# Exact softmax path: one ScalarE activation per head, with maxima and sums handled on VectorE

## The diff under test

In the exact path VectorE now keeps the maxima without sign, subtracts them from the scores of the head into `probs`, ScalarE exponentiates those four tiles in place in one activation, and VectorE sums them. The bias tile goes, and a semaphore for the sums comes.

```diff
--- before.py
+++ after.py
@@ -138,7 +138,6 @@
         x_probs_T = sb("x_probs_T", [P, T])
         x_msa = sb("x_msa", [P, NT, D])
         x_max = sb("x_max", [P, NT])
-        x_bias = sb("x_bias", [P, NT])
         x_den = sb("x_den", [P, NT])
         x_rden = sb("x_rden", [P, NT])
 
@@ -230,6 +229,7 @@
         s_x_scores = sem("exact_scores_ready")
         s_x_max = sem("exact_max_steps_done")
         s_x_probs = sem("exact_probs_ready")
+        s_x_den = sem("exact_den_done")
         s_x_turned = sem("exact_probs_turned")
         s_x_copied = sem("exact_probs_copied")
         s_x_pv = sem("exact_pv_done")
@@ -401,10 +401,7 @@
             with nc.body("act_exact", valid_engines=[mybir.EngineType.Activation]):
                 for e in range(H):
                     act.wait_ge(s_x_max, 2 * e + 2)
-                    for qt in range(NT):
-                        nc.scalar.activation(probs[:, qt, :], bank[:, XS + qt, :], ACT.Exp, scale=SCALE,
-                                             bias=x_bias[:, qt:qt + 1], accum_out=x_den[:, qt:qt + 1])\
-                            .then_inc(s_x_probs, 1)
+                    nc.scalar.activation(probs[:, 0:NT, :], probs[:, 0:NT, :], ACT.Exp, scale=SCALE).then_inc(s_x_probs, 1)
                 act.br("act_done")
             nc.switch_body("act_done", valid_engines=[mybir.EngineType.Activation])
 
@@ -594,7 +591,7 @@
                         mm = nc.tensor.matmul(bank[:, XS + qt, :], x_q[rows_of, tile(qt)], x_k[rows_of, :], start=True,
                                               stop=True)
                     mm.then_inc(s_x_scores, 1)
-                    pe.wait_ge(s_x_probs, NT * (e + 1))
+                    pe.wait_ge(s_x_probs, e + 1)
                     for qt in range(NT):
                         for kt in range(NT):
                             mm = nc.tensor.transpose(bank[:, XO, tile(kt)], probs[:, qt, tile(kt)], ident[:, :])
@@ -799,16 +796,20 @@
                         dve.wait_ge(s_x_k_ps, g + 1)
                         nc.vector.tensor_copy(x_k[:, :], bank[:, XJ + 1, :]).then_inc(s_x_qk, 1)
                     dve.wait_ge(s_x_scores, e + 1)
-                    nc.vector.tensor_reduce(x_max[:, :], bank[:, XS:XS + NT, :], AX_X, ALU.max, negate=True)\
+                    nc.vector.tensor_reduce(x_max[:, :], bank[:, XS:XS + NT, :], AX_X, ALU.max).then_inc(s_x_max, 1)
+                    dve.wait_ge(s_x_max, 2 * e + 1)
+                    nc.vector.tensor_tensor(probs[:, 0:NT, :], bank[:, XS:XS + NT, :],
+                                            x_max[:, :].unsqueeze(2).to_broadcast([P, NT, T]), ALU.subtract)\
                         .then_inc(s_x_max, 1)
-                    dve.wait_ge(s_x_max, 2 * e + 1)
-                    nc.vector.tensor_scalar(x_bias[:, :], x_max[:, :], SCALE, None, ALU.mult).then_inc(s_x_max, 1)
+                    dve.wait_ge(s_x_probs, e + 1)
+                    nc.vector.tensor_reduce(x_den[:, :], probs[:, 0:NT, :], AX_X, ALU.add).then_inc(s_x_den, 1)
                     for qt in range(NT):
                         dve.wait_ge(s_x_turned, NT * e + qt + 1)
                         if qt:
                             dve.wait_ge(s_x_pv, NT * e + qt)
                         nc.vector.tensor_copy(x_probs_T[:, :], bank[:, XO, :]).then_inc(s_x_copied, 1)
                     dve.wait_ge(s_x_pv, NT * (e + 1))
+                    dve.wait_ge(s_x_den, e + 1)
                     nc.vector.reciprocal(x_rden[:, :], x_den[:, :]).then_inc(s_x_rden, 1)
                     dve.wait_ge(s_x_rden, e + 1)
                     at = GH * DH * j + DH * g
```

## The computation

```python
xn = layernorm(z)
scores = einsum('bhqd,bhkd->bhqk', q, k) * scale      # q, k, v from layernorm(xn) * ln_w + ln_b
attn = softmax(scores, axis=-1)
msa = einsum('bhqk,bhkd->bhqd', attn, v)
out = z + (xn + msa_cat @ W_proj + b_proj) + sigmoid(xr @ W_r.T) * (relu(xk @ W_k.T) ** 2 @ W_v.T)
```

## The kernel as it stood

| | |
|---|---|
| median of 3 runs | 50.2 us (49.75 to 51.94) |
| the profiled execution's own time | 50.44 us |
| its span on the slowest core | 48.6 us, 889 instructions |
| spans of the 8 cores | 47.2 to 48.6 us |
| busy: PE, ACT, DVE, POOL | 40.6, 33.9, 27.2, 17.3 us |
| chain that ended last, by engine | ACT 45%, PE 27%, DMA 7%, issue 5%, DVE 4% |
| largest line of the chain | L383, the activation of the main path, 38% |

### One profiled run, no edit

The page is one execution under the profiler, slowest core; times in us unless marked ns, Lnnn a source line. Parts: engine busy times, 40 slices in busy tenths (PEclk is TensorE's granted clock), DMA queues, the critical chain, the costliest instruction groups (busy, mean ns, idle before and its releaser), DMA issues.

```text
span 48.6 us, 889 instructions; the slowest of 8 cores (47.2 to 48.6 us)
## 1 busy us (share of the span) xinstructions
PE 40.6 (84%) x330; PEld 18.3 (38%) x330; DVE 27.2 (56%) x79; ACT 33.9 (70%) x33; POOL 17.3 (36%) x28
## 2 busy tenths in 40 slices
PE   3999489968999999999999999989998997971000
PEld 3999157423822222422232272722222326640000
DVE  0034974798799995598998492073054008953000
ACT  3710034678999999999999999999989895040000
POOL 3975430599995999000000798200000000000000
PEclk9999999999999999999999999999999999999965
DMA  0462757000000000000000000000000000004100
GB/s 0 128 122 80 45 111 275 0 0 0 0 0 0 13 0 0 0 0 0 7 0 0 0 0 0 0 0 13 0 0 0 0 0 0 0 0 170 53 20 0
DMA packets 1014, 1.26 MB, mean 26 GB/s; under 512 B 112, under 2 KB 880, under 8 KB 1008
## 3 DMA queue, kind: packets, MB, share of 16 engines
q1 hardware_dynamic: 1008, 1.19, 10.0%
HBM read 0.93 MB, written 0.26 MB: 24 GB/s over the span
## 4 chain that ended last, share of the span: by engine, by line
ACT 45%; PE 27%; DMA 7%; issue 5%; DVE 4%; POOL 2%; SPq 1%; ACTq 0%; DVEq 0%
ACT probs L383 38%; PE bank L469 8%; DMA cols_z_sb<-cols_z 7%; PE bank L454 4%; ACT probs L392 3%; PE bank L484 2%; PE bank L537 2%; PE bank L534 2%; PE bank L478 2%; ACT probs L375 2%; PE bank L565 2%; POOL rstd L319 2%; PE bank L423 2%; ACT gate L387 1%; PE bank L529 1%
## 5 line engine op out<-in xcount | busy, mean ns | idle before, releaser
L383 ACT ACTIVATE probs<-bank 128x1536 f32<-128x1536 f32 (+3 forms) x21 | 25.9, 1356 | 0.5 <-PE bank L454 0.3
L469 PE MATMUL bank<-probs,v_sb 128*32 128x512 f32 (+1 forms) x128 | 16.0, 577 | 0.0
L454 PE MATMUL bank<-q_st,k_st 32*128 32x512 f16 (+1 forms) x60 | 7.9, 370 | 0.4 <-ACT probs L383 0.2
L454 PEld LDWEIGHTS bank<-q_st,k_st 32*128 32x128 f16 x60 | 2.1, 91 | 13.8 <-ACT probs L383 11.6
L654 DVE STREAM_TRANSPOSE o_T<-bank 128x512 f32<-128x512 f32 (+2 forms) x5 | 3.0, 601 | 7.4 <-PE bank L469 7.4
L519 PE MATMUL bank<-const-float32-0.0 128*128 128x128 f32 x22 | 5.0, 414 | 0.8 <-PEq L857 0.8
L519 PEld LDWEIGHTS bank<-const-float32-0.0 128*128 128x128 f32 x22 | 4.7, 321 | 0.7 <-issue 0.7
L469 PEld LDWEIGHTS bank<-probs,v_sb 128*32 128x32 f32 x128 | 2.6, 108 | 3.4 <-issue 3.3
L347 POOL TENSOR_TENSOR k_act<-k_relu 128x512 f32<-128x512 f32 x1 | 1.0, 1039 | 7.7 <-DVE k_relu L750 7.7
L365 ACT ACTIVATE zn_T<-bank,cols_z_sb 128x128 f32<-128x128 f32 x2 | 0.9, 458 | 3.5 <-PE bank L529 3.5
L336 POOL TENSOR_SCALAR xn<-cols_z_sb,mean_var,rstd 128x128 f32<-128x128 f32 x4 | 3.1, 787 | 0.0
(11 more groups left out here) (83 smaller groups left out, 54.3 us busy)
## 6 DMA issues: line engine op xcount, KB each, us to landing
w_sb<-w_rest SPq DMA_DIRECT2D x1, 384.0 KB, 3.6
out<-y_sb SPq DMA_DIRECT2D x1, 192.0 KB, 1.8
cols_z_sb<-cols_z SPq DMA_DIRECT2D x1, 136.0 KB, 2.4
cols_z_sb<-cols_z SPq DMA_DIRECT2D x1, 128.0 KB, 3.5
w_pair_sb<-w_first SPq DMA_DIRECT2D x1, 128.0 KB, 3.4
row_sb<-rows SPq DMA_DIRECT2D x1, 128.0 KB, 3.5
out<-y_sb SPq DMA_DIRECT2D x1, 64.0 KB, 1.6
```

The source lines that it names most:

```text
L383: nc.scalar.activation(probs[:, at:at + n, wide], bank[:, first:first + n, wide], ACT.Exp, scale=EXP_SCALE, bias=-SHIFT).then_inc(s_probs, 1)
L454: mm = nc.tensor.matmul(bank[:, first + i, wide], k_st[own, g, tile(kt)], q_st[own, g, wide], start=True, stop=True)
L469: mm = nc.tensor.matmul(bank[CW * j:CW * (j + 1), at, wide], v_sb[:, kt, GH * g + j, :], probs[:, slot(GH * u + j), wide], start=kt == 0, ...
```

## Measured

New time over old: 0.9472, so faster.

The changed kernel takes 48.32 us (median of 4 runs, 47.23 to 49.34) against 50.14 us (median of 4, 49.75 to 51.94). The ratio of the times is 0.9472, with a 95% interval of 0.9349 to 0.9594: 5.3% faster, though no changed instruction runs. The ratio leaves out executions in which cores were disturbed; two of the four of after were, which is why the ratio is lower than that of the medians, 0.964.

What follows compares the result with a forecast made beforehand. The prediction took the chain of waits to end with the flag at 44.47 us, followed by a 4.1 us tail without engine work. With nothing executed changed, 50.2 + 0 = 50.2 us; it forecast 50.1 us, range 49.7 to 50.7.

Steps and rivals of the forecast that it cites:

- That the exact path doesn't run: Whole kernel: ScalarE's 33 instructions are fewer than the exact path's 64 activations, so no core takes the changed path.
- That nothing is saved in the work that runs: Executed instructions: none removed, added or moved; 48 activations go and 16 subtractions and 16 sums come, all unexecuted.
- The sum, 50.2 + 0 us: Whole kernel: 50.2 us before plus 0 us for the change, as the branch goes the same way.
- That code position could matter through the tail: Last 4.1 us without engine work: a later or extra code fetch would show there, as skipped bodies change length.
- a longer body of VectorE that fetches late, 51.3 us: Behind VectorE's branch: late fetch grows the 4.1 us tail by about a quarter; slower by over 2%, chance 0.05.
- The range, 49.7 to 50.7 us: Whole kernel's time: no change, the median moving by some tenths; within 2%, chance 0.92.

## Review

### Why the prediction was wrong

The main cause of the outcome: ScalarE no longer waits for code behind the branch that skips the exact path. Before, its first instruction behind that branch came 2.73 to 3.67 us after it; after the change, 0.46 to 0.47 us, on eight cores each. The end barrier of the program, and so the time, hung on it. With ScalarE's body alone shortened, from 128 instructions to 32, the kernel took 47.56 us; with that body alone long again in the changed kernel, 50.14 us.

- **That the exact path doesn't run** was right. ScalarE has 33 busy instructions before and after, TensorE 330, VectorE 79.
- **That nothing is saved in the work that runs** was right up to the flag, which comes at 44.32 us before and 44.01 us after; those 0.3 us are a quicker landing of the input.
- **The sum, 50.2 + 0 us, was the step that failed.** It put the effect of the skipped code at nothing. The 4.17 us behind the last operation were carried over whole, though they were named as the place where a fetch would show, and the prediction did not ask which engine ends them: the branches and the DRAINs there are in the trace, and they show four engines that wait 2.6 us for ScalarE. The tail fell to 1.55 us. From the 50.44 us of the profiled execution before, 2.6 us of tail and 0.3 us of earlier flag lead to the 47.5 us of the one after. (The forecast of 50.1 us is 0.1 under its own sum, without a term for it.)
- **That code position could matter through the tail** was the right mechanism, named only for the other side: a longer body of VectorE that fetches late, 51.3 us (a quarter of 4.1 us on 50.2 us is nearer 51.2). Nothing of VectorE showed. Its body grew from 188 to 220 operations in the built program, and its DRAIN came 0.61 us behind its branch on every core, before and after. The engine whose body shrank was the one that had been paying.
- **The range, 49.7 to 50.7 us,** could not hold the result, because it let the time vary by some tenths, while the wait is there in full or not at all: with 112 instructions for ScalarE to jump over the gap stayed at 0.47 us, with 128 it was 2.7 us and more.

The cause goes one step deeper than length. With the old, long body and 32 needless waits in front of ScalarE's branch, the gap fell to 0.47 us too (the kernel took 47.79 us against 50.73 us, with an interval that alone would not decide), and a fetch appeared in the middle of the run, behind ScalarE's 59th recorded instruction on all eight cores. So ScalarE calls its next block of code when it comes far enough. In the kernel before it branched at its 50th and, as these runs are best read, jumped behind what it held. The Trainium skill, "Runtime: NRT & Kernel Launch", section "Instruction fetch mechanics", describes both halves: the next block is brought while the present one runs, and a branch out of the two held blocks waits for a DMA. For ScalarE these traces agree, with packets of 8 KB where the section has blocks of 16 KiB.

Open: the gap is longer than the packet. On the slowest core of before, the first packet behind the branch starts 0.94 us after it and takes 0.53 us, and then 1.8 us pass before the DRAIN (1.5 us if it is the second that ScalarE waits for, which starts 1.28 us after the branch and takes 0.49 us). What they are spent on, and why the gap varies by 0.9 us between cores, no run here tells. The exact place of the edge is an estimate. In the compiled program an instruction has 64 bytes, so an 8 KB packet holds 128 of them. Counted there, the instruction behind which the fetch in mid-run starts is ScalarE's 66th; the DRAIN is the 195th in the slow kernel before and the 179th with 112 instructions to jump over, which was fast. A block that starts at the 66th or a little ahead of it ends 128 later, between the two.

Open too, and a limit of the explanation: the other engines jump farther and show no gap. VectorE, with its branch as the 105th of its compiled program, has its DRAIN as the 296th before and the 328th after, and comes to it 0.61 us behind the branch both times; TensorE has branch and DRAIN at the 697th and 2652nd, 0.44 us apart. Both carry the branch hint that did nothing visible for ScalarE. Whether the hint spares them, or more code held, no run here tells, as none took their hints away.

### What to carry to other kernels

A skipped body is not free by being skipped: for ScalarE here it depended on whether the jump landed in code that the engine held. When a tail without engine work is longer than its stores, ask for the branch and barrier lines of each engine: the one whose DRAIN is late is the one to look at. The cure was a shorter body for that engine (47.56 us), or more instructions ahead of its branch, so that its next block came early (gap 0.47 us). Any edit of code that doesn't run should be timed, as it moves the target of a jump.

### What the runs showed of the hardware

- ScalarE's jump over 128 instructions cost 2.2 to 3.2 us more (2.7 to 3.7 us against 0.47 us) than one over 112, or than the same jump with a code packet fetched in mid-run: about 5% of this kernel.
- TensorE jumps over 621 operations (as the built program lists them) of its exact body and shows no such gap (its DRAIN came 0.43 to 0.44 us after its branch before the change, on eight cores); ScalarE, over 128, does. The size of the body doesn't rank the engines.
- Packets of code were 16 KB on queue 8 and 8 KB on queue 14. Without the hint of its branch ScalarE's gap stayed in the same range (2.75 to 3.82 against 2.73 to 3.67 us).
- 31 recorded waits on a semaphore that already has its value are 38 ns long each, start about 77 ns apart (3.18 to 5.48 us) and end within ScalarE's idle time.
